# Attention and two scans: maxima at the head of VectorE's step, the key-bias term in ScalarE's bias, the output bias added at the end, x asked for in setup, scan steps reordered

**Profile.** How to read it: one execution, slowest core, us unless ns; L and a number is a source line. 1 busy time by engine, 2 the same in 40 slices (tenths; PEclk the granted TensorE clock), 3 DMA queues, 4 the chain that set the end, 5 groups by cost and what they waited for, 6 DMA issues and landing times. The chain is left out here.

```text
span 4030.7 us, 58693 instructions
## 1 busy us (share of the span) xinstructions
PE 3648.9 (91%) x15228; PEld 2139.1 (53%) x15228; DVE 3350.3 (83%) x5571; ACT 3255.7 (81%) x11217; POOL 2927.4 (73%) x2076
## 2 busy tenths in 40 slices
PE   6999999999999999999999999995876999999877
PEld 3454454454445445445445544443554777777555
DVE  5999999999999999999999999993766666666441
ACT  4999999999999999999999999992335777777531
POOL 3888878878887887888888888884653777777710
PEclk7999999999999999999999999998876999999868
DMA  1000000000000000000000000001101111111317
GB/s 43 1 1 1 11 1 1 11 1 1 11 1 1 1 11 1 1 11 1 1 11 1 1 1 1 1 1 39 37 28 37 54 52 55 51 53 55 113 47 253
DMA packets 84857, 100.89 MB, mean 25 GB/s; under 512 B 10424, under 2 KB 46716, under 8 KB 84540
## 3 DMA queue, kind: packets, MB, share of 16 engines
q1 hardware_dynamic: 83228, 95.99, 7.8%
q10 hardware_dynamic: 1312, 1.31, 0.1%
HBM read 84.17 MB, written 4.72 MB: 22 GB/s over the span
## 5 line engine op out<-in xcount | busy, mean ns | idle before, releaser
L445 POOL TENSOR_TENSOR a_s<-a_s,a_row_inv 128x1024 f32<-128x1024 f32 x512 | 974.2, 1903 | 494.3 <-DVE a_row_inv L516 494.3
L450 POOL TENSOR_TENSOR a_s<-a_s,a_col_inv 128x1024 f32<-128x1024 f32 x512 | 1212.6, 2369 | 0.6 <-DVE a_col_inv L504 0.6
L400 ACT ACTIVATE a_s<-a_ps_s,a_minus_top 128x64 f32<-128x64 f32 x4096 | 1134.1, 337 | 86.2 <-DVE a_minus_top L476 71.1
L286 PE MATMUL a_ps_s<-a_x_k,a_q_t 128*128 128x512 f32 x2048 | 1003.5, 613 | 100.7 <-ACT a_s L400 98.4
L498 DVE TENSOR_REDUCE a_col_sum<-a_s 128x64 f32<-128x1024 f32 x512 | 998.6, 1950 | 0.0
L297 PE MATMUL a_ps_u<-a_a_t,a_x_tok 128*128 128x512 f32 x2048 | 964.1, 593 | 2.7 <-ACT a_u_t L377 2.6
L400 ACT ACTIVATION_READ_ACCUMULATOR a_s<-a_ps_s,a_minus_top 128x1 f32 x3072 | 724.1, 236 | 0.0
L36 PEld LDWEIGHTS a_ps_t<-ident,a_s 128*128 128x128 f32 x4096 | 476.1, 141 | 313.4 <-issue 260.0
L297 PEld LDWEIGHTS a_ps_u<-a_a_t,a_x_tok 128*128 128x128 f32 x2048 | 387.3, 190 | 480.4 <-issue 476.5
L476 DVE TENSOR_REDUCE a_minus_top<-a_ps_s 128x16 f32<-128x1024 f32 x512 | 622.4, 1216 | 21.7 <-PE a_ps_s L286 21.7
L370 ACT ACTIVATE a_a_t<-a_ps_t 128x512 f32<-128x512 f32 x1024 | 581.1, 652 | 23.0 <-PE a_ps_t L36 23.0
(11 more groups left out here) (240 smaller groups left out, 4695.3 us busy)
## 6 DMA issues: line engine op xcount, KB each, us to landing
m_reach<-sums SPq DMA_DIRECT2D x128, 256.0 KB, 3.1
ring_w<-in_L_ffn_weight SPq DMA_DIRECT2D x128, 256.0 KB, 7.5
a_x_in<-in_x SPq DMA_DIRECT2D x8, 512.0 KB, 4.6
a_x_tok<-in_x SPq DMA_DIRECT2D x16, 256.0 KB, 5.8
f_x<-in_x SPq DMA_DIRECT2D x16, 256.0 KB, 2.8
u_t_all<-f_u_t SPq DMA_DIRECT2D x16, 256.0 KB, 2.3
m_c_t<-m_bc_t SPq DMA_DIRECT2D x32, 128.0 KB, 2.2
out<-e_out SPq DMA_DIRECT2D x16, 256.0 KB, 2.3
```

Source lines behind the costliest of these rows:

```text
L286: last = nc.tensor.matmul(ps_s[:, t % 2, half * 512:half * 512 + 512], q_t[:, u % 2, j * P:(j + 1) * P], x_k[:, b % 2, half * 512:half * 5 ...
L400: last = nc.scalar.activation(s[:, t % RING, g * L:(g + 1) * L], ps_s[:, t % 2, g * L:(g + 1) * L], ACT.Exp, bias=minus_top[:, t % 2, g:g ...
L445: pool.tensor_tensor(view, view, row_inv[:, t % 2, :, None].to_broadcast([P, F, L]), ALU.mult).then_inc(scaled1, 1)
L450: pool.tensor_tensor(view, view, col_inv[:, t % 2, None, :].to_broadcast([P, F, L]), ALU.mult).then_inc(scaled2, 1)
```

**Timings so far.**

| What | Value |
|---|---|
| Time before | 4030.67 us, median of 3 runs (4027.4 to 4032.35) |
| Time of the profiled execution | 4032.4 us |
| Span of the profile | 4030.7 us |
| Busy: PE / DVE / ACT / POOL | 91% / 83% / 81% / 73% of the span |
| Granted TensorE clock, mean | 0.957 of full speed |
| POOL L445, row scaling, x512 | 974.2 us busy, 494.3 idle before it |
| DVE L476, maxima, x512 | 622.4 us busy, 21.7 idle before it |
| DVE L509, row sums, x512 | 416.8 us busy, 72.5 idle before it |
| PE L286, scores, x2048 | 1003.5 us busy, 100.7 idle before them |
| ACT L370, copies of turned weights, 128x512, x1024 | 581.1 us busy, 652 ns each |
| ACT L400, far exponentials, x4096 | 1134.1 us busy, 86.2 idle before them |

**Task.**

```
q, k, v = proj(wq, bq), proj(wk, bk), proj(wv, bv)       # (b, h, l, f, c), b=8 h=8 l=64 f=16 c=128
scores = einsum('bhlfc,bhmgc->bhlfmg', q, k) / sqrt(c)
a = softmax(scores, axis=4)                               # over m (64)
a = softmax(a, axis=5)                                    # over g (16)
z = einsum('bhlfmg,bhmgc->bhlfc', a, v)
attn_out = z @ wo.T + bo
z1 = layer_norm(attn_out + x)
x = layer_norm(relu(z1 @ w1.T + b1) @ w2.T + b2 + z1)
# second layer, per direction, in chunks over the tokens:
z, xbc, dt = split(norm(x) @ in_proj);  xbc = silu(conv4(xbc))
Y = (C B^T * decay) (x dt) + C state * exp(sums) + x D    # the state is carried from chunk to chunk
yg = Y * silu(z);  x += (yg * rsqrt(mean(yg^2) + eps) * norm_w) @ out_proj
# then: gate, softmax over tokens, top 8 tokens of each of 64 experts, two-layer expert, scatter-add
```

**Change tried.** In attention: DVE finds the maxima ahead of the row sums; the column reciprocal goes ahead of the row reciprocal; the small operation that made the near half's whole offset is gone, the shift takes the maxima directly, and the near exponential adds the key-bias term as its per-partition bias (the term is now made with a negative sign). The accumulator is no longer filled in setup; POOL's addition at the end of each 512 rows takes the bias row instead of the old accumulator, which makes it a write. x of the first batch is asked for in setup, between the biases and bo. In the scans: PE makes y and the state of the item before it turns the gated y of the older one, and multiplies by out_proj after the new item's turns; ACT makes the convolution base first and copies the turned y after the decay; DVE does its second and third tap one place earlier.

```diff
+def load_batch(sp, d, k, b):
+
+    rows = d["x"][b].rearrange("l f c -> (l f) c")
+    sp.dma_start(k["x_in"][:, b % 2], rows.rearrange("(i p) c -> p i c", p=P)).then_inc(k["batch_loaded"][b % 2], 16)
+    for two in range(2):
+        sp.dma_start(k["x_tok"][L * two:L * two + L, b % 2],
+                     d["x"][b].rearrange("l (i two) c -> two l i c", two=2)[two]).then_inc(k["batch_loaded"][b % 2], 16)
...
             for n, name in enumerate(("bq", "bk", "bv")):
                 sp.dma_start(b_qkv[:, n], d["L0_conv_" + name].rearrange("(c h) -> c h", h=H)).then_inc(b_loaded, 16)
+            load_batch(sp, d, k, 0)
             sp.dma_start(b_o[:], d["L0_conv_bo"].rearrange("(a c) -> a c", a=1).to_broadcast([P, C])).then_inc(b_loaded, 16)
...
-            nc.scalar.activation(k["b_score"][:], ps_b[:, 0:3 * H].rearrange("p (n h) -> p n h", n=3), ACT.Copy, scale=SCALE).then_inc(kept, 1)
+            nc.scalar.activation(k["b_score"][:, 0, :], ps_b[:, 0:H], ACT.Copy, scale=SCALE).then_inc(kept, 1)
+            nc.scalar.activation(k["b_score"][:, 1:3, :], ps_b[:, H:3 * H].rearrange("p (n h) -> p n h", n=2), ACT.Copy, scale=-SCALE).then_inc(kept, 1)
...
-            nc.vector.tensor_tensor(k["acc"][:], ps_a[:, None, 0:C].to_broadcast([P, ALL, C]), b_o[:, None, :].to_broadcast([P, ALL, C]),
-                                    ALU.add).then_inc(rows_made, 1)
+            nc.vector.tensor_tensor(k["bias_row"][:], ps_a[:, 0:C], b_o[:], ALU.add).then_inc(rows_made, 1)
...
+            for b in range(1, B):
...
+                load_batch(sp, d, k, b)
...
+                b, part, h = unit(t // UNIT)
                 act.wait_ge(shifted, t + 1)
-                nc.scalar.activation(s[:, t % RING, 0:NEAR * L], s[:, t % RING, 0:NEAR * L], ACT.Exp).then_inc(exp_near, 1)
+                nc.scalar.activation(s[:, t % RING, 0:NEAR * L], s[:, t % RING, 0:NEAR * L], ACT.Exp,
+                                     bias=q_bk[:, b % 2, UNIT * part + t % UNIT, h:h + 1]).then_inc(exp_near, 1)
 
...
-                pool.tensor_tensor(out, out, z_rows[:], ALU.add).then_inc(added, 1)
+                pool.tensor_tensor(out, z_rows[:], k["bias_row"][:, None, :].to_broadcast([P, UNIT, C]), ALU.add).then_inc(added, 1)
...
-            def whole_offset(t):
+            def shift(t):
                 b, part, h = unit(t // UNIT)
                 if t % UNIT == 0:
                     dve.wait_ge(q_bk_made, b + 1)
                 dve.wait_ge(maxed, t + 1)
-                r = q_bk[:, b % 2, UNIT * part + t % UNIT, h:h + 1]
-                nc.vector.tensor_scalar(minus_all[:, t % 2], minus_top[:, t % 2, 0:NEAR], r, None, ALU.subtract).then_inc(offset, 1)
-
-            def shift(t):
-                b, part, h = unit(t // UNIT)
-                dve.wait_ge(offset, t + 1)
                 if t >= RING:
                     dve.wait_ge(filled, fill["turn", t - RING, 1] + 1)
-                r = q_bk[:, b % 2, UNIT * part + t % UNIT, h:h + 1]
                 nc.vector.scalar_tensor_tensor(out=s[:, t % RING].rearrange("p (g m) -> p g m", g=F)[:, 0:NEAR, :],
-                                               in0=ps_s[:, t % 2].rearrange("p (g m) -> p g m", g=F)[:, 0:NEAR, :], scalar=r,
-                                               in1=minus_all[:, t % 2, :, None].to_broadcast([P, NEAR, L]), op0=ALU.add, op1=ALU.add).then_inc(shifted, 1)
+                                               in0=ps_s[:, t % 2].rearrange("p (g m) -> p g m", g=F)[:, 0:NEAR, :],
+                                               scalar=q_bk[:, b % 2, UNIT * part + t % UNIT, h:h + 1],
+                                               in1=minus_top[:, t % 2, 0:NEAR, None].to_broadcast([P, NEAR, L]),
+                                               op0=ALU.subtract, op1=ALU.add).then_inc(shifted, 1)
...
             for n in range(END + 1):
-                if 0 <= n - 2 < N:
-                    row_sums(n - 2)
                 if 0 <= n - 1 < N:
                     top(n - 1)
                 if 0 <= n - 2 < N:
-                    row_inverse(n - 2)
-                if 0 <= n - 1 < N:
-                    whole_offset(n - 1)
+                    row_sums(n - 2)
                 if 0 <= n - 5 < N:
                     column_inverse(n - 5)
+                if 0 <= n - 2 < N:
+                    row_inverse(n - 2)
                 if 0 <= n - 1 < N:
                     shift(n - 1)
                 if 0 <= n - 4 < N:
...
             for n in range(ITEMS + 3):
-                i = n - 3
-                if i >= 0:
-                    pe.wait_ge(y_gated, i + 1)
-                    if i >= 1:
-                        pe.wait_ge(out_added, i)
-                    for j in range(2):
-                        last = transpose(nc, ps_o[:, j * P:(j + 1) * P], y3[:, i % 2, j * P:(j + 1) * P], k["ident"][:])
-                    last.then_inc(y_turned, 1)
                 i = n - 2
                 if 0 <= i < ITEMS:
...
                 i = n - 3
                 if i >= 0:
-                    side = item(i)[0]
-                    pe.wait_ge(y_copied, i + 1)
+                    pe.wait_ge(y_gated, i + 1)
+                    if i >= 1:
+                        pe.wait_ge(out_added, i)
                     for j in range(2):
-                        last = nc.tensor.matmul(ps_o[:, 2 * P:3 * P], y_t[:, j, :], w_out[:, side, j, :], start=(j == 0), stop=(j == 1))
-                    last.then_inc(out_made, 1)
+                        last = transpose(nc, ps_o[:, j * P:(j + 1) * P], y3[:, i % 2, j * P:(j + 1) * P], k["ident"][:])
+                    last.then_inc(y_turned, 1)
                 if n < ITEMS:
                     side, b, c, slot, cols = item(n)
...
+                i = n - 3
+                if i >= 0:
+                    side = item(i)[0]
+                    pe.wait_ge(y_copied, i + 1)
+                    for j in range(2):
+                        last = nc.tensor.matmul(ps_o[:, 2 * P:3 * P], y_t[:, j, :], w_out[:, side, j, :], start=(j == 0), stop=(j == 1))
+                    last.then_inc(out_made, 1)
...
             for n in range(ITEMS + 3):
+                m = group_at(n - 1)
+                if m is not None:
+                    base(m)
                 i = n - 3
                 if i >= 0:
                     act.wait_ge(y_gated, i + 1)
@@ -1149,13 +1153,6 @@
                     if i >= 1:
                         act.wait_ge(squared, i)
                     nc.scalar.activation(square[:], y3[:, i % 2], ACT.Square, scale=D_INNER ** -0.5, accum_out=mean[:, i % 2:i % 2 + 1]).then_inc(squared, 1)
-                    act.wait_ge(y_turned, i + 1)
-                    if i >= 1:
-                        act.wait_ge(out_made, i)
-                    nc.scalar.activation(y_t[:].rearrange("p j l -> p (j l)"), ps_o[:, 0:2 * P], ACT.Copy).then_inc(y_copied, 1)
...
+                if i >= 0:
+                    act.wait_ge(y_turned, i + 1)
+                    if i >= 1:
+                        act.wait_ge(out_made, i)
+                    nc.scalar.activation(y_t[:].rearrange("p j l -> p (j l)"), ps_o[:, 0:2 * P], ACT.Copy).then_inc(y_copied, 1)
...
@@ -1302,6 +1304,7 @@
                 m = group_at(n - 1)
                 if m is not None:
                     tap(m, 0)
+                    tap(m, 1)
                 i = n - 2
                 if 0 <= i < ITEMS:
                     side, b, c, slot, cols = item(i)
@@ -1311,7 +1314,7 @@
                         dve.wait_ge(y_summed, i)
                     nc.vector.tensor_tensor(heads4(y0[:]), heads4(ps_y[:, 1, :]), per_head(since, i).to_broadcast([P, HEADS, HEAD]), ALU.mult).then_inc(y_since, 1)
                 if m is not None:
-                    tap(m, 1)
+                    tap(m, 2)
                 if 0 <= i < ITEMS:
                     dve.wait_ge(y_since, i + 1)
                     if i >= 2:
@@ -1321,8 +1324,6 @@
                     dve.wait_ge(state_made, i + 1)
                     dve.wait_ge(state_faded, i // 2 + 1)
                     nc.vector.tensor_tensor(state[:, B // 2 * side + b // 2, :], faded[:, i // 2 % 2], ps_s[:, 0:HP], ALU.add).then_inc(state_done, 1)
-                if m is not None:
-                    tap(m, 2)
                 i = n - 3
                 if i >= 0:
                     side, b, c, slot, cols = item(i)
@@ -1735,8 +1736,11 @@
         keep("acc", [P, ALL, C])
         keep("dt", [P, ALL, 2 * HEADS])
         with ExitStack() as early:
-            for name, shape in (("w_score", [P, H, P]), ("w_value", [P, H, P]), ("b_score", [P, 3, H])):
+            for name, shape in (("w_score", [P, H, P]), ("w_value", [P, H, P]), ("b_score", [P, 3, H]), ("bias_row", [P, C]),
+                                ("x_in", [P, 2, TILES, C]), ("x_tok", [P, 2, TILES, C])):
                 k[name] = early.enter_context(nc.sbuf_tensor(name, shape, F32))
+            early_sem = semaphores(nc, early)
```

(18 more changed lines are left out.)

**Effect.** Faster: a run takes 3.3% less time than it did.

The changed kernel took 3898.43 us (median of 4 runs, 3894.49 to 3901.18) against 4031.09 us before: a ratio of 0.967, 95% interval 0.966 to 0.969, or 132.7 us less. 3940 had been forecast, with 3900 as the low end. The profiled execution has a span of 3899.5 us.

What follows compares the result with a forecast made beforehand. In attention DVE was taken to set plain steps and ACT every fourth, leaving ACT's average after the change; in the scans PE was mostly busy. 4030.7 - 50 (attention) - 13 (setup) - 28 (scans) = 3940 us, range 3900 to 3985.

Steps and rivals of the forecast that it cites:

- the main cause: Attention: with maxima first, ACT gets them some 0.7 us sooner, against 0.30 us of waiting per plain step.
- One of the waits that were to go: Attention: DVE's wait at the row sums, where it would have work instead; DVE's waits summed to 63.5 us.
- attention's term: Attention: average step from 5.25 to 5.15 us, 0.1 us times 512 steps, 50 us saved.
- The removed small operation: Attention, DVE: the operation of 0.18 us, half hidden in the next, is gone; part of the 50 us.
- The scans: 28 us forecast: Scans: PE's waits ahead of turning y fill with ready work; 28 us saved, at most 50.
- What was feared there: Scans: y's copy, now behind the decay, may hold PE; no size given.
- Setup: 13 us forecast: Setup: DVE's 8.69 us fill goes and most of PE's 16.63 us gap closes; 13 us saved.
- What the bias load gives back: Setup: b_o, loaded behind 1 MB of x, gives back some of the saving; no size given.
- The way to slower: Attention: later row reciprocal delays POOL's scaling and ACT's second exponential 0.3 us per step, 150 us, 4090 us; slower 0.03.

**Why the prediction was right in direction and too small in size.**

**The direction and the main cause held.** The largest part of the gain was forecast to come from DVE's step in attention: maxima ahead of the row sums, so that ACT does not wait for them and works on. With the old order of DVE's step alone put back, and everything else of the change kept, the kernel took 3979.8 us against 3898.4: the order carries all of attention's 76 us, and it is the main cause of the gain. The means is a ring, a chain of waits that comes back to where it started. In the old order DVE's row sums stood ahead of the next maxima and waited for the near exponential; the next far exponentials waited for those maxima; the near exponential comes behind the far ones. Every fourth step ACT has a query copy in that ring, and the trace before shows it closed with gaps of 0.04 us: 5.44 us from far exponentials to far exponentials, where DVE's own work is 5.03. With the maxima first, the next far exponentials no longer hang on this step's near one. ACT can run ahead in the three plain steps and spend that lead in the fourth. Its idle time ahead of the far exponentials fell from 86.2 to 5.7 us. With the new order, the small operation back and no bias, DVE's row sums start every 5.00 us in the fourth step too; four steps take 20.0 us against 20.6 before, about 73 us over 128 such fours (an estimate from these rows) of the 87 us by which attention is shorter in that run (2610.1 us against 2696.7). Where the other 14 us come from was not looked into.

**One of the waits that were to go did not.** DVE was to find work where it stood for the near exponential, at the row sums. It stood there 72.5 us before and 90.6 us after, because ACT had become the engine without slack.

**The size of attention's term was wrong: 50 us forecast, 76 measured.** The forecast put the average step at 5.25 us before and at 5.10 after (5.02 for ACT's own work and 0.08 for batch changes), and then took 5.15 with no reason for the last 0.05. That is the step that failed: 0.05 us in each of 512 steps is 26 us, the whole shortfall, and 5.25 less 5.10 would have given 77. Over the stretch from 100 to 2500 us, batch changes included, a step was 5.21 us before and 5.07 after (461 and 473 near exponentials).

That 5.10 came so near to 5.07 is luck, since what went into it was wrong both ways. ACT's own plain step was taken as 4.73 us, the step of 5.03 less a recorded wait of 0.30. That wait is counted from the end of the operation ahead, and ACT's operations overlap: started back to back, the far exponentials of two plain steps are 4.54 us apart in the run with the small operation back and no bias (1504.32 to 1508.86 us in its timeline), and the heavy fourth step, taken as 5.9, is 5.59 us there from near exponential to near exponential. So ACT's own average was put at 5.02 us and was 4.80. Two costs had no term: the bias, which brings the average to (3 x 4.64 + 5.69) / 4 = 4.90 us, and 0.33 us of waiting for PE behind each heavy step, which makes it 4.99 (19.94 / 4). The average before, 5.25 us against 5.21, had its fourth step too long as well (5.9, and 5.44 in the trace) and no batch changes in it.

**The removed small operation was booked as a gain; with the bias that took its place it is none.** With the order kept and that operation put back, and the bias gone from the near exponential, the kernel took 3889.2 us: 9 us less than the changed one by the medians, and the slowest of its four runs (3893.0) is under the fastest of the changed kernel (3894.5), though the two were timed in different sessions, whose times of the kernel before were 4031.9 and 4031.1. With the bias left out and the operation still gone the kernel took 3857.1 us. So the removal by itself is worth 32 us and the bias costs 41. By the length of attention: 2696.7 us before, 2610.1 with the new order, 2576.7 with the operation gone too, and 2620.7 with the bias, which is the changed kernel. The change moved work from DVE to ACT, where the bias costs 0.09 us in each near exponential (0.61 us to the next start against 0.52), and ACT was the engine without slack once the operation was gone: from 100 to 2500 us ACT stood still 11 us and DVE 84, 0.41 of them at the row sums of the fourth step read. The Trainium skill, "ScalarE: Activation LUTs", section "What ACT_TABLE_LOAD costs", says of this: "each `[128,1]` pointer operand adds ≈ 93 ns". The runs agree, with 0.09 us. The prediction had no term for it.

**The scans: 28 us forecast, 49 measured.** PE's idle time, 7% of the stretch read, was rightly named as the most that could go; the step that failed is that only about half of it was booked. All of it went: PE was busy 599.69 of 600 us after, 560.80 before. Before, from 3150 to 3600 us, PE stood 17.6 us ahead of the turning of y and 11.6 us ahead of the product that the convolution reads. Scaled to the 703.9 us of the scans (an estimate), the first is 28 us, as much as was booked, and the second, 18 us, has no term in the forecast. With all three engines' old order in the scans the kernel took 3944.7 us. What was feared there, y's late copy holding up PE, is real only if one side is moved alone: with ACT and DVE moved and PE not, PE waited 41.6 us of 450 for that copy, and the kernel took 3961.5 us; with PE moved and the others not, ACT waited 209.0 us of 450 for the turned y, and it took 4308.8 us. The gain belongs to the pair.

**Setup: 13 us forecast, 11.2 measured.** PE's first scores came at 36.10 us instead of 47.32. The 8.69 us fill and the wait for x went as said. What the bias load gives back was named without a size: the biases were complete at 13.57 us instead of 9.33, because the output bias now stands behind x and the wait is for all of them. PE stood 3.26 us, and its next 16 products took 3.54 us instead of 2.26; at the end of the products of the weights PE was 6.9 us later than before (27.65 against 20.73 us). From there to the first scores it took 8.5 us instead of 26.6. Some 3 us of that saving are not the wait itself: PE's 35 instructions ahead of and around the first scores took 6.73 us instead of 9.86, at a mean granted clock of 0.81 (28 to 37 us) instead of 0.50 (37 to 48 us before, behind 16.63 us in which PE stood still). No run moved that one load, so its price is read from the two traces only.

**The way to slower did not come.** The later row reciprocal was to hold up POOL and ACT's second exponential. POOL still stood 417.8 us ahead of the row scaling (494.3 before), and ACT's wait for POOL is 0.4 us in the whole page.

**Not foreseen and not settled:** behind the scans, where nothing was changed, the kernel takes 5.5 us longer (233.8 against 228.3). In its first 50 us the granted clock of PE has a mean of 0.59 (before: 0.76), with more of the time at 1.2 GHz. With the scans' old order the stretch took 231.6 us. No run isolates it.

**What to carry to other kernels.**

When several engines work through fixed orders on tiles that are a few steps apart, look for rings: follow one wait's releaser back until the same operation comes again, and count the steps it spans. An example is row sums -> maxima -> far and near exponentials -> row sums. A ring that closes once per step lets no engine save up a lead for a heavy step; moving one operation that needs nothing of the ring ahead of it can be worth more than removing an operation (87 us against 32 here). Before an operation is folded into another engine's operand, look at which engine will have no slack afterwards. Where one engine hands its result to another, try the new order on both sides together: here each side alone made the kernel slower than neither. And take an engine's own step from start to start, not from recorded lengths and waits.

**What the runs showed of the hardware that was not expected.**

- A bias given per partition made the near exponential (128 x 512) 0.09 us longer from its start to the next one's, and its recorded length 0.76 to 0.77 us in plain steps with DVE's old order put back, against 0.67 before.
- ACT's recorded lengths are no price where it never idles. The far exponentials (128 x 64) were recorded at 337 ns on average before and 651 ns after, yet they start 0.29 us apart in both. Over three gapless steps after, the recorded length of one grows from 0.35 to 0.42 to 0.48 us. Start-to-start distances are what adds up. The Trainium skill, "ScalarE: Activation LUTs", section "What ACT_TABLE_LOAD costs", says that such operations, back to back, overlap by about 93 ns. The overlap measured here is larger: a near exponential of 0.67 us before was followed after 0.52 us, and one of 0.78 us after was followed after 0.61, 0.15 and 0.17 us; the measurement decides.
- In the scans with PE's order alone moved, PE stood still for 66 of 450 us and its granted clock had a mean of 0.72; before, it stood still for 29 of 450 us at a clock of 1.00. PE's busy time per instruction rose from 0.167 us (420.78 us for 2521, before) to 0.243 us (384.18 for 1581). No run varies the gaps alone, so that they brought the clock down is not shown.
